# A transformer stack on one core: the first batch's first expert mixture computed with all experts, row moves spaced, a new timetable

### What is the reference?

```python
logits = jnp.einsum('bsd,de->bse', x, router_w) + router_b
topk_scores, topk_idx = jax.lax.top_k(logits, TOP_K)      # TOP_K = 2 of 8 experts
topk_gates = jax.nn.softmax(topk_scores, axis=-1)
...
    h = jax.nn.relu(jnp.einsum('bsd,df->bsf', x, w1) + bb1)     # 128 -> 512
    y = jnp.einsum('bsf,fd->bsd', h, w2) + bb2                  # 512 -> 128
    return (acc + y * c[..., None], None)
...
x = x + 0.5 * _L0_ffn_ref(_layernorm(x, axis=-1), ...)          # mixture 1
x = x + _L0_attn_ref(_layernorm(x, axis=-1), ...)
x = x + 0.5 * _L0_ffn_ref(_layernorm(x, axis=-1), ...)          # mixture 2
x = x + 0.5 * _L1_ffn_ref(_layernorm(x, axis=-1), ...)
x = x + _L1_attn_ref(_layernorm(x, axis=-1), ...)
x = x + 0.5 * _L1_ffn_ref(_layernorm(x, axis=-1), ...)
```

### Which lines change?

Batch 0's first mixture is taken out of routing. Its rows go through all eight experts (dhid, dres), and each tile adds the result times its share, which is zero for experts not chosen. The hidden layer's 32 matmuls have 512 columns. Batches 1 to 7 form two phases (3 and 4 batches) in place of three; the second mixture's phases stay. The second layer's weights are loaded expert by expert with the first layer's. The timetable's durations are replaced by others, most with a delay of their own after the plus sign. The timetable keeps the starts of row scatters (from the second phase on) and gathers 2.2 us apart, and where its order has too little GpSimd work between two of them, a small power instruction is put there.

```diff
-ORDER = [(1, (0, 1)), (1, (2, 3, 4)), (1, (5, 6, 7)), (2, (0, 1)), (2, (2, 3, 4)), (2, (5, 6, 7))]
+
+
+def of(mixture, *batches):
+    return [(mixture, b) for b in batches]
+
+
+ORDER = [of(1, 1, 2, 3), of(1, 4, 5, 6, 7), of(2, 0, 1), of(2, 2, 3, 4), of(2, 5, 6, 7)]
+DENSE = of(1, 0)
 PHASES = len(ORDER)
-USES = [(m, b) for m, batches in ORDER for b in batches]
+USES = DENSE + [x for uses in ORDER for x in uses]
 UNIT = {x: q for q, x in enumerate(USES)}
 
 
...
+    "dhid": ("P0.88 A0.6",
+            [(0, 1)], 1),
+    "dres": ("P0.97 D0.45",
+            [(0, 1)], 1),
...
-    "scat": ("G2.55+2.5", [], 1),
...
+    "scat": ("G1.15 G1.15+3",
+            [], 1),
...
-    "comb": ("G2.5+2.5 D0.75", [], 1),
...
+    "comb": ("G1.15 G1.15+3 D0.66+0.15",
+            [], 1),
...
 SLACK = 0.1
+ROWS_APART, ROWS_CALL = 2.2, 1.15
...
+def mixed(m, b):
+    return ("dres", 4 * NE - 1, 1) if (m, b) in DENSE else ("comb", first_tile(m, b) + 3, 2)
 
 
...
+    if stage == "dhid":
+        return [[("prep", 0, 5), ("split", u // NC, 0)], [("dres", 4 * (u // NC - 2) + 3, 0)]][k]
+    if stage == "dres":
+        return [[("dhid", NC * (u // 4) + 3, 1), ("bias", 0, 3), ("sload", u // 4, 0)], [("prep", 0, 9)]][k]
     if stage == "hid":
-        return [[("zin", PAIR[u][0], 2), ("wload", u, 0)] + ([("res", *PAIR[u - HB])] if u >= HB else []), []][k]
...
+def moves_rows(stage, u, k):
+
+    return k < 2 and (stage == "scat" and OF_TILE[u] > 0 or stage == "comb")
+
+
+def pauses(rows):
+
+    out, between = set(), ROWS_APART
+    for _, stage, u, k, engine in rows:
+        if engine == "G":
+            if moves_rows(stage, u, k):
+                if between + ROWS_CALL < ROWS_APART - 0.25:
+                    out.add((stage, u, k))
+                between = 0.0
+            else:
+                between += float(STAGES[stage][0].split()[k].partition("<")[0][1:].partition("+")[0])
+    return out
+
+
...
+            if moves_rows(stage, u, k):
+                start = max(start, free["R"])
...
+        if moves_rows(stage, u, k):
+            free["R"] = start + ROWS_APART
...
+        def mixture_done(w, m, b):
+
+            if (m, b) in DENSE:
+                w.wait_ge(*d_dres.at(4 * NE - 1, "x"))
+            else:
+                w.wait_ge(*d_comb.at(first_tile(m, b) + 3, "y2"))
+
+        def rows_of(q):
+
+            return z0t if q == 0 else pb[q % 2]
+
+        def hidden(e_, c):
+
+            return (hb[c], (tb[1][2], tb[1][3], tb[1][4], tb[0][4])[c])[e_ % 2]
 
...
-                e.dma_start(w2r[:, :, :], a["w2"]).then_inc(l_w2, 16)
...
+                e.dma_start(w2r[:, n, :], a["w2"][:, n, :]).then_inc(l_w2[n], 16)
...
+            def dhid(i):
+                e_, c = divmod(i, NC)
+                o = take("dhid", i, 0, a_dhid.at(i, "h"))
+                w.wait_ge(*a_prep.at(0, "zt"))
+                w.wait_ge(*p_split.at(e_, "w"))
+                mm(o, P[:, e_, 128 * c:128 * c + 128], z0t[:, :], True, True).then_inc(*t_dhid.step(i, "h"))
+                yield
+
+            def dres(i):
+                e_, j = divmod(i, 4)
+                o = take("dres", i, 0, d_dres.at(i, "x"))
+                w.wait_ge(*d_init.at(0, "ones"))
+                w.wait_ge(*d_bias.at(0, "b"))
+                w.wait_ge(l_w2[e_], 16)
+                w.wait_ge(*a_dhid.at(NC * e_ + NC - 1, "h"))
+                mm(o[:, 0:128], ones[:, :], bias[:, 128 * e_:128 * e_ + 128], True, False, skip_group_check=True)
+                for c in range(NC):
+                    t = mm(o[:, 0:128], hidden(e_, c)[:, j, :], w2r[:, e_, 128 * c:128 * c + 128], False, c == NC - 1,
+                           skip_group_check=True)
+                t.then_inc(*t_dres.step(i, "y"))
                 yield
 
...
+                if fq is None:
+                    w.wait_ge(*f.at(q, "g2"))
+                    for k in range(2):
+                        e.tensor_tensor(shares[:, k, :, :], io, fx[:, :, k:k + 1].to_broadcast([128, 4, 8]), ALU.is_equal
+                                        ).then_inc(*f.step(q, f"o{k + 1}"))
+                    for k, g_ in enumerate((g1, g2)):
+                        w.wait_ge(*f.at(q, f"o{k + 1}"))
+                        e.tensor_tensor(shares[:, k, :, :], shares[:, k, :, :], g_.unsqueeze(2).to_broadcast([128, 4, 8]), ALU.mult
+                                        ).then_inc(*d_share.step(0, f"g{k + 1}"))
+                    w.wait_ge(*d_share.at(0, "g2"))
+                    e.tensor_tensor(shares[:, 2, :, :], shares[:, 0, :, :], shares[:, 1, :, :], ALU.add).then_inc(*f.step(q, "c"))
+                    yield
+                    return
...
+            def dres(i):
+                e_, j = divmod(i, 4)
+                x = xs[:, DENSE[0][1], j, :]
+                w.wait_ge(*t_dres.at(i, "y"))
+                w.wait_ge(*d_prep.at(0, "c"))
+                w.wait_ge(*a_prep.at(0, "z"))
+                if e_:
+                    w.wait_ge(*d_dres.at(i - 4, "x"))
+                e.scalar_tensor_tensor(out=x, in0=shared("dres", i, 0)[:, 0:128], scalar=shares[:, 2, j, e_:e_ + 1], in1=x, op0=ALU.mult,
+                                       op1=ALU.add).then_inc(*d_dres.step(i, "x"))
+                yield
+
...
+            def dhid(i):
+                e_, c = divmod(i, NC)
+                w.wait_ge(*t_dhid.at(i, "h"))
+                w.wait_ge(*p_split.at(3, "w"))
+                if e_ >= 2:
+                    w.wait_ge(*t_dres.at(4 * (e_ - 2) + 3, "y"))
+                e.activation(flat(hidden(e_, c)[:, :, :]), shared("dhid", i, 0), ACT.Relu).then_inc(*a_dhid.step(i, "h"))
                 yield
 
...
+            paused = [0]
+
+            def pause(stage, t, k):
+
+                if (stage, t, k) in pause_at:
+                    n = paused[0]
+                    paused[0] += 1
+                    if n:
+                        w.wait_ge(*p_pause.at(n - 1, "p"))
+                    e.tensor_tensor(spare, one8[:, 0:4], mhalf, ALU.pow).then_inc(*p_pause.step(n, "p"))
+
...
                 for k in range(2):
+                    pause("scat", t, k)
                     e.indirect_dma_start(zd[f % 2], bass.IndirectOffsetOnAxis(ap=pos[:, f % 2, k, i:i + 1], axis=0),
                                          zb[:, q % ZR, i % 4, :], None).then_inc(s_slot[f % 2], 16)
-                yield
+                    yield
 
```

More of the change, by code:

```diff
@@ L37, in __init__ @@
     def __init__(self, f):
-        self.units = len(ORDER[f][1])
+        self.units = len(ORDER[f])
         self.tiles, self.blocks = self.units * S // 128, (2 * self.units * S + NE * (SB - 1)) // SB
-        self.unit, self.tile, self.block = 0, 0, 0
+        self.unit, self.tile, self.block = len(DENSE), 0, 0
         if f:
@@ L48 @@
     PHASE.append(Phase(_f))
-OF_UNIT = [f for f in range(PHASES) for _ in range(PHASE[f].units)]
+OF_UNIT = [None] * len(DENSE) + [f for f in range(PHASES) for _ in range(PHASE[f].units)]
 OF_TILE = [f for f in range(PHASES) for _ in range(PHASE[f].tiles)]
@@ L54, with first_tile @@
 SLOTS = KB * SB
+def first_tile(m, b):
+    return 4 * (UNIT[m, b] - len(DENSE))
 def pieces_of(f, start, end):
@@ L103 @@
 STAGES = {
[24 rows of a table removed]
[L128 to L135, removed]
[54 rows of a table added]
+            [(9, 10), (11, 12)], TAILS),
+    "mxb": ("D1.39+0.18 G1.08 D0.1 A1.54+0.15 D1.09+0.17 G1.05 D1.55 D0.6+0.16 G1.05 P0.45+0.2 A0.48+0.15 "
+            "P1.11+0.2 D0.6 S0.1+3",
+            [(9, 10), (11, 12)], TAILS),
[5 rows of a table added]
+            [(6, 7), (8, 9), (10, 11), (12, 13), (16, 17), (22, 23), (24, 25), (26, 27), (28, 29), (30, 31), (32, 33), (34, 35), (36, 38)], TAILS),
 }
 SLACK = 0.1
+ROWS_APART, ROWS_CALL = 2.2, 1.15
 PASSES = 8
@@ L153, in follows @@
     if stage == "xload":
-        return [("sload", NE - 1, 0)]
+        return [("sload", 1 if u < 2 else NE - 1, 0)]
     if stage == "late":
@@ L162, in follows @@
         if k == 3:
-            return [("scat", last_tile(OF_UNIT[u - ZR]), 0)] if u >= ZR else []
+            return [("scat", last_tile(OF_UNIT[u - ZR]), 1)] if u >= ZR + len(DENSE) else [("prep", u - ZR, 4)]
         if k == 6:
             return [("first", 0, 0)]
-        return [("route", OF_UNIT[u] - 1, 1)] if k == 9 else []
+        return [("route", OF_UNIT[u] - 1, 1)] if k == 9 and OF_UNIT[u] else []
     if stage == "route":
@@ L169, in follows @@
             return [("prep", PHASE[u].unit + j, 9) for j in range(PHASE[u].units)] + [("first", 0, 1)]
-        return [("comb", last_tile(u - 2), 1)] if u >= 2 else []
+        return [("comb", last_tile(u - 2), 2)] if u >= 2 else []
     if stage == "scat":
-        return [("route", OF_TILE[u], 1)]
+        return [("route", OF_TILE[u], 1)] if k == 0 else []
     if stage == "wload":
@@ L175, in follows @@
     if stage == "zin":
-        return [[("scat", last_tile(OF_PAIR[u]), 0), ("zin", u - ZP, 1)], [], [("hid", sum(PAIRS[u - ZH]) - 1, 0)] if u >= ZH else []][k]
```

(75 more changed lines are left out.)

### Where does the old version spend its time?

The page is one execution under the profiler, slowest core; times in us unless marked ns, Lnnn a source line. Parts: engine busy times, 40 slices in busy tenths (PEclk is TensorE's granted clock), DMA queues, the critical chain, the costliest instruction groups (busy, mean ns, idle before and its releaser), DMA issues.

```text
span 965.4 us, 23012 instructions
## 1 busy us (share of the span) xinstructions
PE 835.8 (87%) x7489; PEld 614.4 (64%) x7489; DVE 619.0 (64%) x1918; ACT 551.8 (57%) x1221; POOL 512.5 (53%) x714
## 2 busy tenths in 40 slices
PE   2179979999999999899998999899979998956993
PEld 2179979866565565565645565568969896534562
DVE  7550162267768687778986867794323645799657
ACT  2145535535667577576765576676545657536942
POOL 6627445556324237677332387754377525866333
PEclk9999989989999999999999999999988999976997
DMA  8878757786443334444424163522756551110001
GB/s 309 315 254 260 201 143 219 211 222 186 112 133 90 100 82 128 140 132 114 127 68 133 56 174 111 153 74 84 205 176 188 159 149 28 41 35 13 1 1 43
DMA packets 117270, 129.65 MB, mean 134 GB/s; under 512 B 14883, under 2 KB 84643, under 8 KB 117030
## 3 DMA queue, kind: packets, MB, share of 16 engines
q1 hardware_dynamic: 108966, 111.39, 39.8%
q0 software_dynamic: 8192, 16.79, 6.0%
HBM read 87.37 MB, written 40.37 MB: 132 GB/s over the span
## 4 chain that ended last, share of the span: by engine, by line
PE 59%; DVE 11%; SPq 10%; POOL 6%; ACT 5%; issue 5%; DMA 4%; ACTq 0%; DVEq 0%; POOLq 0%
PE bank L701 53%; PE bank L713 6%; SPq L659 3%; POOL yg L1587 2%; SPq L682 2%; SPq L671 2%; POOL z_scratch L1575 2%; DMA Qs<-q_scratch 2%; ACT P L1459 1%; SPq L646 1%; ACT zb L1377 1%; DMA yg<-y_scratch,pos 1%; DVE sm_m L1213 1%; DVE sm_f L1036 1%; SPq L647 1%
## 5 line engine op out<-in xcount | busy, mean ns | idle before, releaser
L1213 DVE TENSOR_REDUCE sm_m<-bank 128x4 f32<-128x512 f32 (+2 forms) x320 | 206.3, 683 | 58.5 <-PE bank L701 57.8
L1459 ACT ACTIVATE P<-bank 128x512 f32<-128x512 f32 x320 | 176.8, 598 | 61.7 <-PE bank L701 60.8
L1609 POOL TENSOR_SCALAR_AFFINE_SELECT P<-P 128x256 f32<-128x256 f32 (+1 forms) x320 | 117.1, 377 | 160.6 <-ACT P L1459 156.8
L701 PE MATMUL bank<-w2r,hb 128*128 x1360 | 190.4, 285 | 0.0
L701 PE MATMUL bank<-zt,wt 128*128 128x128 f32 x1360 | 182.7, 285 | 0.6 <-issue 0.4
L701 PEld LDWEIGHTS bank<-zt,wt 128*128 128x128 f32 x1360 | 167.2, 198 | 10.1 <-issue 5.9
L701 PEld LDWEIGHTS bank<-w2r,hb 128*128 128x128 f32 x1360 | 168.6, 195 | 3.1 <-issue 1.3
L1575 POOL DMA_INDIRECT z_scratch<-zb,pos x128 | 126.2, 986 | 76.4 <-DVE pos L1137 41.6
L1418 ACT ACTIVATE hb<-bank 128x512 f32<-128x512 f32 x170 | 101.3, 596 | 90.6 <-PE bank L701 89.7
L1587 POOL DMA_INDIRECT yg<-y_scratch,pos x128 | 125.1, 977 | 44.7 <-issue 31.8
L701 PE MATMUL bank<-P,Va 128*16 128x512 f32 (+3 forms) x1024 | 90.2, 442 | 0.0
(11 more groups left out here) (218 smaller groups left out, 1369.5 us busy)
## 6 DMA issues: line engine op xcount, KB each, us to landing
wt<-w_scratch SPq DMA_DIRECT2D x170, 256.0 KB
zin<-z_scratch SPq DMA_DIRECT2D x82, 128.0 KB
y_scratch<-yt SPq DMA_DIRECT2D x82, 128.0 KB
q_scratch<-qpart SPq DMA_DIRECT2D x48, 128.0 KB
k_scratch<-kpart SPq DMA_DIRECT2D x48, 128.0 KB
Ks<-k_scratch SPq DMA_DIRECT2D x64, 96.0 KB
Qs<-q_scratch SPq DMA_DIRECT2D x64, 96.0 KB
z_scratch<-P SPq DMA_DIRECT2D x6, 512.0 KB, 5.2
```

Of the source, the lines that this page charges most:

```text
L701: return e.matmul(o, lhs, rhs, start=start, stop=stop, **kw)
L1213: e.tensor_reduce(to, of, AX.X, ALU.max, negate=True).then_inc(*d_max.step(i, f"m{s_}"))
L1459: e.activation(P[:, (2 * i + s_) % PR, :], shared("scor", i, 0, s_), ACT.Exp, scale=SCALE).then_inc(*a_sc.step(i, f"e{s_}"))
L1609: e.affine_select(out=v, in_=v, compare_op=ALU.is_ge, fill=0.0, base=0, channel_multiplier=-1, pattern=pattern).then_inc(*p_sc.step(i, f"m ...
```

### How long did it take before?

| what | before |
|---|---|
| median of 3 runs | 969.92 us |
| the three runs | 965.59, 969.92, 2001.81 us |
| the profiled execution | 967.16 us, its span 965.4 us |
| TensorE (PE) busy | 835.8 us, 87% |
| VectorE (DVE) busy | 619.0 us, 64% |
| ScalarE (ACT) busy | 551.8 us, 57% |
| GpSimd (POOL) busy | 512.5 us, 53% |
| mean granted TensorE clock | 0.956 of full speed |
| TensorE busy, 0 to 60 us | 15.2 us |
| TensorE busy, 200 to 800 us | 566.6 us |
| TensorE busy, 850 to 965 us | 80.1 us |

### Faster or slower?

Run time stayed within half a per cent, down by 0.39%.

| | before | changed |
|---|---|---|
| median of 31 runs each | 966.83 us | 963.57 us |
| the profiled execution's span | 965.4 us | 963.5 us |
| TensorE busy | 835.8 us | 868.1 us |
| GpSimd busy | 512.5 us | 636.2 us |
| mean granted TensorE clock | 0.956 | 0.944 |

The ratio is 0.9961, 95% interval 0.9943 to 0.9978: faster by 0.4%, where 12.8 us or 1.3% had been forecast. One of the 31 executions of the kernel before took 2001.81 us; the highest of the changed kernel is 968.73 us. Why that one was long stays open.

What follows compares the result with a forecast made beforehand. The prediction took TensorE to bound the kernel. From 967 us, +30 us net work, -34 us filled idle time (together -4 us) and -9 us for order and the rest gave 954 us, range 934 to 980.

Steps and rivals of the forecast that it cites:

- TensorE is the bound, and the dense mixture fills its idle head: In the head, before 60 us, batch 0's dense mixture was to fill 34 us of TensorE's idle time.
- The dense mixture costs 30 us of extra TensorE work net: On TensorE, 32 dense blocks add 60 us and 15 fewer routed blocks save 30 us: net +30 us.
- forecast as -4: On TensorE, 30 us of net added work less 34 us of filled idle time: -4 us.
- An earlier attention for batch 0, fewer row moves and truer durations give 9 us: Attention some 30 us earlier, 16 scatters and gathers off GpSimd, less TensorE idling after the head: -9 us allowed.
- The spacing of row moves costs next to nothing, because between two of them there is mostly other work: On GpSimd, row moves kept 2.2 us apart mostly have other work between; no term in the sum.
- The price of 0.9 us a call: On GpSimd, the 2.2 us spacing adds about 0.9 us a row move where nothing else stands between.
- The counter-case, gathers at the end spread out: Tail: 24 gathers each spaced 0.9 us more and a worse order add 25 us: 992 us; slower by over 2%: 0.11.

### Why was the prediction wrong?

The main cause of the small gain: the change puts 121 pause instructions on GpSimd, and they take back about three quarters of what the rest wins. With the order of every engine kept and only the pauses left out the kernel took 953.3 us, ratio 0.985, where the changed kernel took 963.6 us, ratio 0.996. The forecast was 954 us.

- **TensorE is the bound, and the dense mixture fills its idle head: right.** 34 us of idle time were to be filled; 33.1 us went before 60 us, 34 us over the whole span.
- **The dense mixture costs 30 us of extra TensorE work net: right.** 15 fewer routed blocks and 32 dense ones were to make 30 us; the changed kernel has 32.3 us more busy time than the kernel before. Four pairs of kernels that differ in little but the dense mixture have 25.7, 28.5, 32.9 and 35.0 us more with it. Net the changed kernel's numbers give -2 us, forecast as -4. The runs bear out that this exchange is worth little: in the spaced order without pauses the kernel took 953.3 us with batch 0 dense and 950.1 us with it routed, ratios 0.985 and 0.987. In other orders dense was 1.1% slower (new durations, no spacing: 968.5 us, ratio 1.001, against 955.2 us, ratio 0.990) or 0.8% faster (old durations: 959.6 us, ratio 0.992), so its sign depends on the order around it.
- **An earlier attention for batch 0, fewer row moves and truer durations give 9 us: the sign holds for the package, not for the durations.** Batch 0's attention begins 41 us earlier (84.4 us, before 125.7 us), where some 30 us were forecast. New durations and spaced order together, without dense mixture and pauses, made 950.1 us, 1.3% or some 12 us under the kernel before. The durations alone made 1.0% less with batch 0 routed and 0.9% more with it dense. Which feature of a timetable makes it good stays open; what the runs show is that another order moves the time by about 1% either way. All that the change does besides the pauses came to 13.6 us (966.8 to 953.3 us) beside a forecast of 13 us. As its parts change their sign with the order, that these sums meet so closely is luck.
- **The spacing of row moves costs next to nothing, because between two of them there is mostly other work: wrong, and this is the step that failed.** The price of 0.9 us a call was near (the next call moves from 1.27 to 2.3 us behind the last), but it was given no term in the sum. In the changed kernel 121 of the 216 spaced moves had too little other work between and got a pause of 1.07 us, 129.3 us of GpSimd. With the order held fixed this cost 10.3 us by the medians. With batch 0 routed 137 pauses cost 2.7%: 982.2 us, ratio 1.014, against 950.1 us, ratio 0.987, though the granted clock was lower too (0.944 to 0.954 against 0.960 to 0.966). The cost is not even: up to 395 us TensorE is as far with pauses as without, though GpSimd has been busy for 59 us more. The largest part that can be named comes where a phase's moves stand in a row, with little else to put between: from 700 to 725 us, at the last phase's scatters, the chain of waits runs through row moves and pauses, and without pauses through TensorE. Not all of the 11.9 us between the two profiled executions is traced to such a place: 8.5 us of it are TensorE busy longer over the same matmuls, in part at a lower granted clock, and whether the pauses bring that about stays open.
- **The counter-case, gathers at the end spread out: right in kind, wrong in place.** The last mixture's 24 gathers start from 814.1 to 851.6 us in the kernel before and from 815.2 to 875.1 us in the changed one, 22.4 us more spread. Yet of the 11.9 us by which the profiled execution with pauses is longer, 10.2 are there by the last scatter, and under 2 us come behind it.

The dense mixture has one effect that wasn't foreseen: it shields the head from the pauses. With batch 0 routed, the second phase's scatters and the first phase's gathers stand in one row of GpSimd work from 77 to 167 us, and TensorE once waits 15.2 us behind it (2.5 us without pauses); with batch 0 dense, it waits at most 4.2 us there. The first score products of attention come 18.8 us later for the pauses with batch 0 routed and 1.3 us later with it dense. That is the main part of why the dense mixture is worth 1.8% with pauses (ratios 0.996 and 1.014) and nothing without them.

### What carries over to other kernels?

A gap in the bound engine's time is worth no more than its length less the work that is added to fill it: here there was 34 us less idle time for 32 us more busy time. A pause instruction has to be priced as work on its engine, counted where its stream runs dense (the calls of one phase in a row) and not by the engine's mean load of 53%. When a list scheduler orders the program, every change of its table reshuffles all of it, which moved the time by 0.3% to 1.6% here, either way; to price one part, hold the order fixed and take away that part alone.

### What did the runs show of the hardware that was not expected?

- A GpSimd power on 128x4 elements takes 1.04 us (median), as long as an indirect DMA's call with 128 rows (medians of 0.95 to 1.04 us).
- Behind another instruction a scatter's call starts after 0.20 us of issue time, behind another such call after 0.30 us, and is then shorter, 0.97 against 1.03 to 1.04 us. So a pause of 1.04 us moves the next call from 1.27 to 2.3 us behind the last.
- From 850 to 900 us TensorE was busy for 29.4 of 50 us, in pieces with waits between, and the mean granted clock there was 0.73 of full speed, so it was at 1.2 GHz for about half of the stretch and at 2.4 GHz for the rest; from 200 to 800 us, busy for 572 of 600 us, it was 0.97.
